# A mixture-of-experts layer whose results are scattered to token order during the experts, instead of gathered after them

## The diff under test

`results_by_expert` becomes `results_by_choice`: beyond 5120 spare rows it has one row for each choice k and token, in the order of the tokens. A table in DRAM, `row_of_result`, says for each place of an expert which of these rows its result goes to. GpSimd fills it first with the spare rows' numbers and then, behind each quarter's scatter of `x`, scatters the numbers of the choices into it, 4 bytes a place (`name_results`, eight indirect DMAs a quarter). In the expert block the table is loaded to SBUF; as soon as a tile of 128 results is in `ye`, GpSimd scatters it by an indirect DMA (40 in all), and SyncE's eight stores go. After the last of them, eight plain loads of 512 KB bring both choices of each quarter in; two of the four quarters use buffers of their own, two the weights' buffers. The 4096 rows of choices are zeroed in the first stage (eight more stores of 512 KB). An expert's place p * 5 + t is now in partition p, tile t (before: t * 128 + p), so a partition's rows are contiguous in DRAM. In the layer norm each quarter is scaled behind the second tile of the next quarter.

```diff
--- before.py
+++ after.py
@@ -88,7 +88,8 @@
         self.zeros = sb("zeros", [P, D])
         rows = EXPERTS * CAPACITY
         self.by_expert = nc.dram_tensor("rows_by_expert", (rows + TOP * B * S, D), F32).ap()
-        self.y_by_expert = nc.dram_tensor("results_by_expert", (rows, D), F32).ap()
+        self.y_by_choice = nc.dram_tensor("results_by_choice", (rows + TOP * B * S, D), F32).ap()
+        self.row_of_result = nc.dram_tensor("row_of_result", (rows + TOP * B * S, 1), I32).ap()
         self.ln_sems = [self.sem("ln_" + n) for n in ("dve_steps", "var_ready", "rstd_ready", "x_ready", "xT_in_psum",
                                                       "xT_copied", "stored")]
         self.zeroed = self.sem("rows_zeroed")
@@ -390,6 +391,10 @@
                 rows_of = core.by_expert[0:EXPERTS * CAPACITY, :].rearrange("(n t p) c -> n p t c", n=PIECES, p=P)
                 sp.dma_start(rows_of[n], core.zeros[:, :].rearrange("p (o c) -> p o c", o=1).to_broadcast(
                     [P, EXPERTS * CAPACITY // P // PIECES, D])).then_inc(core.zeroed, 16)
+                if n < TOP * B * S // BANK:
+                    first = EXPERTS * CAPACITY + n * BANK
+                    sp.dma_start(core.y_by_choice[first:first + BANK, :].rearrange("(t p) c -> p t c", p=P),
+                                 core.zeros[:, :].rearrange("p (o c) -> p o c", o=1).to_broadcast([P, BANK // P, D])).then_inc(core.zeroed, 16)
 
             def compact_sums(n, done):
 
@@ -972,9 +977,10 @@
         self.loaded = core.sem("moe_router_loaded")
         self.weight = core.tile("moe_weight", [P, TOP, TILES])
         self.to_row = core.tile("moe_to_row", [P, TOP, TILES], I32)
-        self.from_row = core.tile("moe_from_row", [P, TOP, TILES], I32)
-        self.setup, self.shifted, self.exp_done, self.chosen_done, self.rows_ready, self.scattered = (
-            core.sem("moe_" + n) for n in ("setup", "shifted", "exp_done", "chosen_done", "rows_ready", "scattered"))
+        self.choice = core.tile("moe_choice", [P, TOP, TILES], I32)
+        self.unused = core.tile("moe_unused_rows", [P, EXPERTS * CAPACITY // P], I32)
+        self.setup, self.shifted, self.exp_done, self.chosen_done, self.rows_ready, self.scattered, self.named, self.cleared = (
+            core.sem("moe_" + n) for n in ("setup", "shifted", "exp_done", "chosen_done", "rows_ready", "scattered", "results_named", "names_cleared"))
 
         def load(sp):
             sp.dma_start(self.w[:, :, :], d["L1_ffn_router_w"].rearrange("(k p) n -> p k n", p=P)).then_inc(self.loaded, 16)
@@ -987,13 +993,24 @@
 def scatter_rows(core, pool, g):
     nc = core.nc
     router = core.weights["router"]
-    pool.wait_ge(core.zeroed, 160)
+    pool.wait_ge(core.zeroed, 288)
     pool.wait_ge(router.rows_ready, g + 1)
     for t in range(g * QUARTER, (g + 1) * QUARTER):
         for k in range(TOP):
             nc.gpsimd.indirect_dma_start(out=core.by_expert[:, :],
                                          out_offset=bass.IndirectOffsetOnAxis(ap=router.to_row[:, k, t:t + 1], axis=0),
                                          in_=core.x[:, t, :], in_offset=None).then_inc(router.scattered, 16)
+
+
+def name_results(core, pool, g):
+    nc = core.nc
+    router = core.weights["router"]
+    pool.wait_ge(router.cleared, 16)
+    for t in range(g * QUARTER, (g + 1) * QUARTER):
+        for k in range(TOP):
+            nc.gpsimd.indirect_dma_start(out=core.row_of_result[:, :],
+                                         out_offset=bass.IndirectOffsetOnAxis(ap=router.to_row[:, k, t:t + 1], axis=0),
+                                         in_=router.choice[:, k, t:t + 1], in_offset=None).then_inc(router.named, 16)
 
 
 def cross_attention(core, d, name, block_diagonal, mask_value):
@@ -1236,6 +1253,10 @@
                 step.after(nc.gpsimd.iota(spare[:, :, :], pattern=[[B * S, K], [P, TILES]], base=E * CAP, channel_multiplier=1,
                                           allow_small_or_imprecise_dtypes=True))
                 step.after(nc.gpsimd.memset(rank[:, :, :], 0.0))
+                step.after(nc.gpsimd.iota(router.choice[:, :, :], pattern=[[B * S, K], [P, TILES]], base=E * CAP, channel_multiplier=1))
+                step.after(nc.gpsimd.iota(router.unused[:, :], pattern=[[1, E * CAP // P]], base=0, channel_multiplier=E * CAP // P))
+                nc.gpsimd.dma_start(core.row_of_result[0:E * CAP, :].rearrange("(p n) o -> p (n o)", p=P), router.unused[:, :]
+                                    ).then_inc(router.cleared, 16)
 
             pool.wait_ge(w_loaded, LOADS)
             for g in range(GROUPS):
@@ -1247,9 +1268,11 @@
                     quarter_power(core, pool, core.nth, g - 1)
                 if ROUTES and 0 <= g - 2:
                     scatter_rows(core, pool, g - 2)
+                    name_results(core, pool, g - 2)
             quarter_power(core, pool, core.nth, LAST)
             if ROUTES:
                 scatter_rows(core, pool, LAST - 1)
+                name_results(core, pool, LAST - 1)
 
         @block.tensor
         def _(pe):
@@ -1575,7 +1598,6 @@
                 elif what == "rows":
                     combine(slot[:, :, :], slot[:, :, :], rk[:, :, :], ALU.add)
                     step.after(nc.vector.tensor_scalar(keep[:, :, :], rk[:, :, :], float(CAP), None, ALU.is_lt))
-                    combine(router.from_row[:, :, tiles], slot[:, :, :], keep[:, :, :], ALU.mult)
                     combine(slot[:, :, :], slot[:, :, :], spare[:, :, tiles], ALU.subtract)
                     combine(slot[:, :, :], slot[:, :, :], keep[:, :, :], ALU.mult)
                     nc.vector.tensor_tensor(router.to_row[:, :, tiles], slot[:, :, :], spare[:, :, tiles], ALU.add
@@ -2329,7 +2351,6 @@
     PER = 2
     UPS = FT * len(PARTS)
     TPS = KT * len(PARTS)
-    GR = 4
 
     with ExitStack() as st:
         def sb(n, shape, dt=F32):
@@ -2339,7 +2360,7 @@
             return core.sem("moe_" + n)
 
         router = core.weights["router"]
-        weight, from_row, scattered = router.weight, router.from_row, router.scattered
+        weight, scattered = router.weight, router.scattered
         xe = sb("x_expert", [P, PER, CT, D])
         xe_high, xe_low = (sb("x_expert_" + n, [P, PER, KT, CAP], F32R) for n in ("high", "low"))
         w1, w2 = sb("w1", [P, PER, KT, F]), sb("w2", [P, PER, FT, D])
@@ -2349,7 +2370,9 @@
         hidden = sb("hidden", [P, FT, CAP])
         h_high, h_low = (sb("hidden_" + n, [P, FT, CAP], F32R) for n in ("high", "low"))
         ye = sb("y_expert", [P, PER, CT, D])
-        got = sb("gathered", [P, GR, K, D])
+        got = [sb(f"got{g}", [P, K, QUARTER, D]) for g in range(2)]
+        got += [w[:, :, :, :].rearrange("p m k n -> p (m k n)").rearrange("p (k t c) -> p k t c", k=K, t=QUARTER) for w in (w1, w2)]
+        result_row = sb("result_row", [P, E, CT], I32)
         tp = st.enter_context(nc.psum_tensor("moe_tp", [P, 2, BANK], F32))
         up = st.enter_context(nc.psum_tensor("moe_up", [P, 3, BANK], F32))
         dn = st.enter_context(nc.psum_tensor("moe_dn", [P, 2, BANK], F32))
@@ -2364,15 +2387,16 @@
                              "dn_done", "dn_copied"))
         x_rounded, w_rounded, w_split, h_rounded, h_split = (
             sem(n) for n in ("x_rounded", "w_rounded", "w_split", "hidden_rounded", "hidden_split"))
-        gathered = [sem(f"gathered{n}") for n in range(GR)]
+        got_loaded = [sem(f"got_loaded{g}") for g in range(QUARTERS)]
+        rows_loaded = [sem(f"result_rows_loaded{n}") for n in range(2)]
         summed = sem("summed")
         block = st.enter_context(nc.Block())
 
         @block.sync
         def _(sp):
             core.start_loads(sp)
-            rows = core.by_expert[0:E * CAP, :].rearrange("(e t p) c -> e p t c", e=E, p=P)
-            results = core.y_by_expert[:, :].rearrange("(e t p) c -> e p t c", e=E, p=P)
+            rows = core.by_expert[0:E * CAP, :].rearrange("(e p t) c -> e p t c", e=E, p=P)
+            names = core.row_of_result[0:E * CAP, :].rearrange("(e p t) o -> p e (t o)", e=E, p=P)
 
             def load_weights(e, m):
                 sp.dma_start(w1[:, m, :, :], d["moe_w1"][e].rearrange("(k p) n -> p k n", p=P)).then_inc(w_loaded[m], 16)
@@ -2386,6 +2410,9 @@
             sp.wait_ge(scattered, 16 * K * TILES)
             for m in range(PER):
                 sp.dma_start(xe[:, m, :, :], rows[m]).then_inc(x_loaded[m], 16)
+            sp.wait_ge(router.named, 16 * K * TILES)
+            for n, (lo, hi) in enumerate(((0, PER), (PER, E))):
+                sp.dma_start(result_row[:, lo:hi, :], names[:, lo:hi, :]).then_inc(rows_loaded[n], 16)
 
             for e in range(E):
                 m = e % PER
@@ -2397,9 +2424,14 @@
                     sp.dma_start(w1[:, m, :, :], d["moe_w1"][e + PER].rearrange("(k p) n -> p k n", p=P)).then_inc(w_loaded[m], 16)
```

(47 more changed lines are left out.)

## What the kernel has to compute

```python
topk_p, topk_i = jax.lax.top_k(probs, K)                  # K = 2, weights normalised
slot = jnp.where(keep, se * cap + rank, E * cap)          # place of a choice among its expert's rows
buf  = jnp.zeros((E * cap + 1, d)).at[slot].set(xf[st])   # rows of the experts
h    = gelu(einsum('ecd,edf->ecf', buf, w1) + b1)
eo   = einsum('ecf,efd->ecd', h, w2) + b2
w    = jnp.where(keep, sw, 0.0)
out  = zeros.at[st].add(eo_flat[slot] * w)                # back to the tokens
x    = layernorm(x + out)
```

## Baseline

| | before |
|---|---|
| median of 3 executions | 1646.35 us (1641.93 to 1648.42) |
| profiled execution | 1641.23 us, span 1639.5 us |
| busy share of the span | PE 85%, VectorE 62%, GpSimd 45%, ScalarE 38% |
| expert block, from SyncE's first weight load | 1431.5 us to 1639.5 us |
| mean granted TensorE clock | 0.939 of full speed |

### One profiled run, no edit

The page is one execution under the profiler, slowest core; times in us unless marked ns, Lnnn a source line. Parts: engine busy times, 40 slices in busy tenths (PEclk is TensorE's granted clock), DMA queues, the critical chain, the costliest instruction groups (busy, mean ns, idle before and its releaser), DMA issues. The chain is left out here.

```text
span 1639.5 us, 22737 instructions
## 1 busy us (share of the span) xinstructions
PE 1395.2 (85%) x7067; PEld 881.4 (54%) x7067; DVE 1022.1 (62%) x2060; ACT 621.8 (38%) x1164; POOL 731.3 (45%) x1011
## 2 busy tenths in 40 slices
PE   7999999999999978899988988888668999459950
PEld 3555555555555558444547963334334554359950
DVE  4666555656555446746659638999666576536646
ACT  2544444444444432243336535111232333047630
POOL 3777777777777841410002012778450003310026
PEclk9999999999999989999999998998889999679985
DMA  3231211222211331742000010000054210154414
GB/s 95 64 104 44 55 41 45 61 49 47 50 45 40 98 109 49 102 117 41 4 1 1 1 36 0 0 1 1 0 121 59 41 22 33 55 181 151 142 62 125
DMA packets 73616, 93.96 MB, mean 57 GB/s; under 512 B 15025, under 2 KB 50882, under 8 KB 73154
## 3 DMA queue, kind: packets, MB, share of 16 engines
q1 hardware_dynamic: 70034, 84.30, 21.2%
q0 software_dynamic: 3072, 8.39, 1.6%
q10 hardware_dynamic: 432, 0.26, 0.1%
HBM read 46.00 MB, written 16.91 MB: 38 GB/s over the span
## 5 line engine op out<-in xcount | busy, mean ns | idle before, releaser
L727 ACT ACTIVATE x_tok<-mla_banks 128x512 f32<-128x512 f32 (+3 forms) x384 | 168.5, 489 | 297.6 <-PE mla_banks L620 293.8
L502 POOL TENSOR_TENSOR mla_sums_by_key<-mla_sums_by_key,x_tok 128x512 f32<-128x512 f32 (+3 forms) x256 | 225.5, 903 | 25.2 <-POOL x_tok L479 11.8
L800 DVE TENSOR_REDUCE mla_part_max<-mla_banks 128x1 f32<-128x512 f32 (+3 forms) x256 | 132.6, 580 | 59.8 <-PE mla_banks L562 33.9
L636 PE MATMUL mla_banks<-x_tok,mla_v_tok 128*64 128x512 f32 (+3 forms) x768 | 145.7, 500 | 24.2 <-POOL x_tok L479 23.2
L176 POOL TENSOR_TENSOR ln_rstd<-ln_var_eps,minus_half 128x4 f32<-128x4 f32 x24 | 27.5, 1157 | 307.4 <-DVE ln_var_eps L168 307.2
L1418 ACT ACTIVATE x_scratch<-x_banks 128x512 f32<-128x512 f32 x160 | 90.9, 599 | 150.2 <-PE x_banks L1344 110.7
L619 PE MATMUL mla_banks<-mla_q_split,mla_k_high 128*128 128x512 f32 (+3 forms) x384 | 147.0, 391 | 0.9 <-DMA mla_q_and_shift<-mla_shift_rows 0.6
L620 PE MATMUL mla_banks<-mla_q_and_shift,mla_k_low_and_one 128*128 128x512 f32 (+3 forms) x384 | 130.0, 347 | 0.0
L1490 DVE TENSOR_REDUCE x_neg_max<-x_banks 128x2 f32<-128x308 f32 x256 | 106.6, 473 | 27.9 <-PE x_banks L1294 26.7
L562 PE MATMUL mla_banks<-mla_k_high,mla_q_split 128*128 128x512 f32 (+3 forms) x384 | 117.2, 386 | 1.4 <-DVE mla_q_split L786 0.5
L619 PEld LDWEIGHTS mla_banks<-mla_q_split,mla_k_high 128*128 128x128 f32 x384 | 72.4, 189 | 64.7 <-issue 55.8
(11 more groups left out here) (334 smaller groups left out, 3490.4 us busy)
## 6 DMA issues: line engine op xcount, KB each, us to landing
mla_k_high<-mla_k_high SPq DMA_DIRECT2D x64, 128.0 KB, 2.3
mla_q_and_shift<-mla_q_split SPq DMA_DIRECT2D x64, 128.0 KB, 2.3
mla_inv_sum<-mla_inverse_sums SPq DMA_DIRECT2D x32, 256.0 KB, 3.9
x_q_stack<-x_chan_high SPq DMA_DIRECT2D x64, 128.0 KB
moe_w<-in_moe_w SPq DMA_DIRECT2D x16, 512.0 KB, 4.5
rows_by_expert<-zeros SPq DMA_DIRECT2D x10, 512.0 KB, 4.1
moe_x_expert<-rows_by_expert SPq DMA_DIRECT2D x8, 640.0 KB, 5.6
results_by_expert<-moe_y_expert SPq DMA_DIRECT2D x8, 640.0 KB, 3.7
```

The lines of the kernel that those rows point to most:

```text
L502: nc.gpsimd.tensor_tensor(so_far, before, pT[:, slot + h, 0:n], ALU.add).then_inc(add_done, 1)
L636: done = nc.tensor.matmul(outp[HEAD[h], BANK - n:], v[:, half * SEQ_TILES + j, h, :], pT[:, slot + h, 0:n], start=(j == 0), stop=(j == QT ...
L727: nc.scalar.activation(pT[:, c % PR, 0:n], ring_t[:, c % TR, 0:n], ACT.Exp).then_inc(exp_done, 1)
L800: nc.vector.tensor_reduce(dst, side_bank(at)[:, 0:size], AX, ALU.max, negate=True).then_inc(n_free, 1)
```

## On the chip

Change in run time: +0.47%.

| | before | after |
|---|---|---|
| median of 6 executions each | 1642.66 us | 1650.32 us (1648.34 to 1655.06) |
| ratio to the kernel before | | 1.0047, 95% interval 1.0029 to 1.0064 |
| profiled execution, span | 1641.23 us, 1639.5 us | 1655.06 us, 1653.2 us |
| mean granted TensorE clock in it | 0.939 | 0.930 |

The changed kernel is slower by 7.7 us (interval 4.8 to 10.5), where -6 us was forecast. Its profiled execution is the slowest of the six, so the difference of the two spans, 13.7 us, is larger than that of the medians.

The account below looks back on a forecast made before the run. The prediction took TensorE as the bound between the expert block's ends and GpSimd's issue of 32 gathers at its end; -10.5 + 2.5 + 1 + 1 = -6 us gave 1640.5 us, 8 times in 10 between 1632 and 1650.

Parts of the forecast that it names:

- The end: End of the expert block: without the 32 gathers VectorE sets the pace, a gain of about 10.5 us.
- The last scatter: End of the expert block: the last scatter of results should take 4.4 us, like the scatter of x.
- the first quarter's loads: End of the expert block: loading the first quarter's 1 MB of results should take about 6.5 us.
- The start of the expert block: Before the expert block: eight scatters need 10.1 us of an 8.5 us gap, delaying everything behind by about 2.5 us.
- The numbers beside the first load: Expert block's start: the last quarter's numbers share DMA engines with the experts' first rows, perhaps 1 us more.
- the forty scatters of results: Within the expert block: five scatters of about 1.26 us fit under TensorE's 15.9 us an expert, no change expected.
- The zero stores: First stage: eight more zero stores, perhaps 1 us more.
- The rival that was named: 4-byte scatters hold the DMA queue, rows behind land some 15 us late, 1655 us; chance of slower 0.14.

## Afterwards

### Why the prediction was wrong

The kernel became 7.7 us slower because filling the table of places, by 4-byte scatters (the numbers, below), costs more at the start of the expert block than the plain loads save at its end, and zeroing the result rows adds to it. The end gained 14.6 us in the profiled executions. Against it stand 10.4 us at the boundary of the expert block, 4 to 7.6 us inside it, some 4 to 5 us in the first stage and about 2 us in the router's stage.

**The end: right, and under-sized.** The step was that without the 32 gathers VectorE sets the pace, for a gain of 10.5 us. VectorE does set the pace: it waits once for the loads and once, 1.12 us, for the last power, and every kernel with the plain loads needs 42.7 to 43.5 us from the last result to the end, where the kernel before needed 57.3. The last scatter took 2.41 us, not 4.4, and the first quarter's loads 4.95 us, not 6.5. The 4.4 us were those of a scatter beside weight loads; scatters of x in the router's stage, without such loads, took 2.4 us too.

**The start of the expert block: the step that failed.** The prediction took the 8.5 us in which GpSimd was idle between its last scatter of x in the cross-attention block and the first in the expert block for room, set eight scatters of 10.1 us into it, and charged 2.5 us in all, which leaves 0.9 us for everything between the last issue and the next block's first. The idle time wasn't room: with the eight in front, GpSimd was idle for 8.64 us behind them. In the changed kernel the last of the eight issues began 2.05 us behind VectorE's last instruction, it landed 6.6 us later, and the expert block began 2.3 us after that, 10.94 us behind VectorE in all. With just these eight moved behind the boundary (and the table's load put later), the block began 0.51 us behind VectorE, and the time fell by 8.9 us to a ratio of 0.9993 of the kernel before: the main cause, shown.

What the boundary waits for can be read from the traces. Three kernels end the block with these eight: the changed one, the one that holds the last quarter's numbers back, and the one with the zero stores moved. The view of the DMAs issued in a window around the last of the eight gives its time to landing in each, in this order:

```profile
row_of_result<-moe_choice,moe_to_row POOLq DMA_INDIRECT x1, 6.6
row_of_result<-moe_choice,moe_to_row POOLq DMA_INDIRECT x1, 6.3
row_of_result<-moe_choice,moe_to_row POOLq DMA_INDIRECT x1, 6.4
```

The issues began at 1443.30, 1436.07 and 1435.48 us, and the next blocks at 1452.19, 1444.64 and 1444.21: 2.3 us after the landing each time, while the time from the end of the issue goes from 7.6 to 7.9 us. So it followed the landing, and not the issue by a fixed time. The five kernels that end the block with scatters of x fit: these landed 2.4 us after issue, so landing and 2.3 us were over before VectorE was done, and the block began 0.50 to 0.51 us behind VectorE. No run put other scatters into this place.

**The numbers beside the first load: right in kind, mis-sized.** The step was that the last quarter's numbers, sharing the DMA engines with the experts' first rows, cost 1 us; they cost 4 to 7.6 (from the block's start to the last result 154.7 and 158.3 us in two executions of the same expert code, 150.7 before). All of it lies ahead of the first rows' landing: from there to the last result the changed kernel took 131.0 us, the kernel before 131.4, so the step that the forty scatters of results fit under TensorE's work held.

Eight scatters of 4 bytes added to the kernel before, with a wait for them long before the gathers, made the first load 9.82 us in place of 4.51, the block's start to last result 157.7 us in place of 150.7, and the kernel 1.0046 times as long; the same eight with 1 KB a piece left 4.29 us, 150.7 us and a ratio of 0.9998. So it is not the number of scatters or their issue, but what differs between these two: the size of a piece, and with it how close the pieces lie, since the 4-byte ones all go into a table of 36 KB. No run separates size from closeness. The Trainium skill, page "DMA: Bandwidth & Descriptors", section "Specifications", says that a DMA reaches line rate from 512 B on and does a read-modify-write below it. These two runs agree with the threshold's direction (a landing of 8.5 us against 3.5, median); that the cause is a read-modify-write no run here shows.

The changed kernel's windows show the engines taken up while little moves (length; busy times of PE, PEld, DVE, ACT, POOL; then PE's clock, DMA share, GB/s):

```profile
1458.00:1464.00 6.00, 0.00 (x0) 0.00 (x0) 2.36 (x2) 1.99 (x2) 4.82 (x4) 0.50 1.05 373
...
1470.00:1474.00 4.00, 0.00 (x0) 0.00 (x0) 0.00 (x0) 0.00 (x0) 2.92 (x4) 0.50 0.69 31
```

With the weight loads a share of 1.05 moves 373 GB/s; with numbers in flight a share of 0.69 moves 31, while the first rows wait. Whose share it is stands in the view of the DMA queues, from 1470 to 1472 us (packets, MB, share of the 16 engines):

```profile
q1 hardware_dynamic: 6, 0.03, 69.2%
```

That is SyncE's queue alone, six packets of the load of rows itself; GpSimd's queue has none in these 2 us, and in the 2 us before, its 64 packets of numbers took 2.4%. So the small pieces don't fill the engines by their own time: beside them the packets of the load become long. By what, the traces don't tell.

Holding the numbers back until the first rows are in made the load 3.8 us, yet gained 1.5 us, no more than the noise: SyncE then waited for the numbers in front of the third expert's weights. With the sixteen of both quarters held and the table's load put later, a 2 KB load landed 13.04 us after its issue. That kernel is the fastest of the variants, 0.9979 of the kernel before, and not the 0.993 to 0.995 that the sum of the parts promised.

**The zero stores: mis-sized.** The term was 1 us. Moved to the gated linear attention, the stores cost 4 to 5 us less (1.0015 against 1.0047). In the first stage they stand in the DMA queues ahead of an 8 KB store which the softmax reads back from DRAM: 4.8 us to landing in place of 1.7, and the round of a head pair in which they lie, 34.9 us, became 39.0.

**Not foreseen: the router's stage.** The first quarter's numbers, 10.1 us on GpSimd, stand in front of its addition of the last quarter's bias: from the stage's first power to VectorE's end 74.9 us in place of 73.1. All five kernels with these numbers take 74.9 to 75.2 us there, the three without them 73.1; no run moved the first quarter's alone.

**The rival that was named** (4-byte scatters hold the DMA queue far longer than their issue, 1655 us, slower 0.14) had the right property of the scatters, with too small a chance: their slow landing counts at the boundary, and what they do to the first load counts behind it. The prediction looked for a price of the new scatters in the rows of the scatters of x; the issue time carried over from 1 KB to 4 bytes, and the landing didn't.

Term by term, -14.6 + 10.4 + 4 to 7.6 + 4 to 5 + 2 is 6 to 10 us; the measured 7.7 (4.8 to 10.5) lies in it. The profiled execution's other 2.8 us lie in stages that the change leaves alone.

### What to carry to other kernels

An engine's idle time ahead of a block's boundary is not room until one knows what the boundary waits for: put a piece of work in front of it, and see whether the boundary moves, and whether it follows the issue or the landing. A scatter's price is not its issue alone but its landing and what it does to the loads beside it: price small pieces by a row with pieces of that size, and keep them away from the loads that the next stage waits for. Bulk stores to an idle-looking queue can be paid by the first small round trip through DRAM behind them.

### What the runs showed of the hardware

- An indirect scatter of 128 pieces took 0.96 us of GpSimd to issue (median), with 0.30 us between two, for 4 bytes a piece as for 1 KB.
- Eight scatters of 4-byte pieces landed 4.3 to 13.8 us after issue, eight of 1 KB pieces 2.4 to 6.0 us, beside the same loads. On nearly idle queues in the changed kernel, the scatters of numbers took 4.6 to 5.6 us (median of a quarter), those of x 2.4.
- Beside the 4-byte scatters the packets of a plain load became long: in the changed kernel six of them, 0.03 MB, filled 69.2% of the 16 engines for 2 us.
- A block that ended with GpSimd's scatters of numbers was followed by the next one 2.3 us after the last of them had landed, in three kernels, 7.6 to 7.9 us after the last issue had ended.
